# A node-feature aggregation kernel: the short superblock put first, the normalization and the start-up work put in another order, and the last sums cut into pieces

### Which function is being tuned?

```python
h = jnp.maximum(_layernorm(x, axis=-1), 0.0)                 # x: 6250 x 128
agg_src  = segment_sum(h[src], dst, num_segments=6250)       # 106250 edges, sorted by dst
agg_edge = segment_sum(edge_attr_128, dst, num_segments=6250)
out = x + relu(concat([h, agg_src, agg_edge], axis=1) @ W.T + b)
```

### What does the change do?

The short superblock of 36 groups comes first and the other sixteen of 48 follow, so the first item stands at tick 20 in place of 26, and the last superblock has 240 columns in place of 180. In the normalization `scales(c)` comes ahead of `statistics(c + 1)`, and `find_tiles` and the comparison of `near` are cut in two, with other work between. The base nodes come by a DMA from `dst` instead of a product and a copy, and the target rows are no longer converted by GpSimd; the conversion of the source rows moves behind the tenth of fourteen window gathers. TensorE turns the first keys and lanes ahead of the source rows and the weights. The keys of the second and third round, the checks and the clearing of the buffers are put at other ticks. The 98 products of the last superblock are spread over six ticks in place of two, with the final products between them; there are four late groups of final tiles in place of three, and the last of them has three tiles in place of two.

```diff
@@ -54,7 +55,9 @@
...
     NSB = -(-GROUPS // SBG)
-    SB_SIZE = [min(SBG, GROUPS - s * SBG) for s in range(NSB)]
+    SB_SIZE = [GROUPS - (NSB - 1) * SBG] + [SBG] * (NSB - 1)
+    SB_GROUP = [sum(SB_SIZE[:s]) for s in range(NSB + 1)]
     GCH = -(-GROUPS // P)
@@ -64,6 +67,12 @@
...
     HOTS = GROUPS // HB
+    SB_END = [SB_GROUP[s + 1] // 2 for s in range(NSB)]
+    def superblock(t):
+        s = next(s for s in range(NSB) if t < SB_END[s])
+        return s, t - SB_GROUP[s] // 2
     COUNT_BATCHES = 44
@@ -94,14 +103,14 @@
...
     LOW_STEP, HIGH_STEP, LOW_BACK = 90, 91, 48
-    LAST_TILE = (NSB - 1) * SBN // P
+    LAST_TILE = SB_GROUP[NSB - 1] * GN // P
     QUADS = [(q, min(q + 4, TILES)) for q in range(0, TILES, 4)]
...
-    FIRST_ITEM = SBP + 2
+    FIRST_ITEM = SB_END[0] + 2
     ITEM_AT = {}
@@ -123,11 +132,10 @@
...
     for s in range(NSB):
-        first = SBP * (s + 1) + 2
-        ticks = range(first, min(first + SBP - 3, PAIRS)) if s < NSB - 1 else range(PAIRS + 1, PAIRS + 3)
+        ticks = range(SB_END[s] + 2, min(SB_END[s + 1] - 1, PAIRS)) if s < NSB - 1 else range(PAIRS + 1, PAIRS + 7)
         for n, t in enumerate(ticks):
             SUM_AT[t] = (s, n * SUMS // len(ticks), (n + 1) * SUMS // len(ticks))
-        SUM_ADD_AT[min(SBP * (s + 2) + 1, PAIRS + 1) if s < NSB - 1 else PAIRS + 4] = s
+        SUM_ADD_AT[min(SB_END[s + 1] + 1, PAIRS + 1) if s < NSB - 1 else max(ticks) + 1] = s
@@ -171,8 +179,8 @@
...
-    AHEAD = max(SUM_AT)
-    assert FINALS[NQ - 1] == QUADS.index((LAST_TILE, LAST_TILE // 4 * 4 + 4)) and XL <= 3
+    AHEAD = PAIRS + 4
+    assert FINALS[NQ - 1] == QUADS.index((LAST_TILE, LAST_TILE // 4 * 4 + 4)) and XL <= 4
     assert ADD_TICK[needed_edges(FINALS[NQ - 1])] < AHEAD
@@ -400,7 +407,7 @@
...
         def final_bank(n):
-            return [cnt[0], made, cnt[1]][n - FIRST_LATE] if FIRST_LATE <= n < NQ else made
+            return [cnt[0], made, cnt[1], sums[NSB % 2]][n - FIRST_LATE] if FIRST_LATE <= n < NQ else made
@@ -431,6 +438,7 @@
...
             sp.dma_start(hx[0:LAST, TILES - 1, :], x[(TILES - 1) * P:nodes, :]).then_inc(s_x[CHUNKS - 1], 16)
+            sp.dma_start(base_i[0:1, 0:FULL], at(dst, 0, [[edges, 1], [BATCH, FULL]]), allow_slow_non_contiguous=True).then_inc(s_base, 16)
             sp.dma_start(rows_i[0:FULL, :], dst[0:FULL * BATCH].rearrange("(n e) -> n e", e=BATCH)).then_inc(s_dst, 16)
@@ -562,9 +570,7 @@
...
                 gather(win_s[:, c, :], from_src, start_i[:, c:c + 1], s_wins[rest])
-                if c == 0:
-                    pool.wait_ge(s_dst, 16)
-                    pool.tensor_copy(rows[0:FULL, :], rows_i[0:FULL, :]).then_inc(s_rowsf, 1)
+                if c == 4:
                     pool.wait_ge(s_src, 16)
@@ -669,14 +675,12 @@
...
                 high_part(c)
+            float_lanes(0)
+            for k in range(2):
+                copy_turned_h(k)
+            copy_lanes(0, cnt[1], 0)
             copy_idx()
-            for k in range(4):
-                copy_turned_h(k)
-            float_lanes(0)
-            for k in range(4, 6):
-                copy_turned_h(k)
-            copy_lanes(0, half[1], 3 * P)
-            for k in range(6, TURNED_EARLY):
+            for k in range(2, TURNED_EARLY):
                 copy_turned_h(k)
@@ -696,15 +700,15 @@
...
                     copy_turned_h(TURN_AT[t])
-                if t == 13:
+                if t == 9:
                     copy_rel()
-                if t == 40:
+                if t == 26:
                     float_lanes(1)
-                if t == 45:
+                if t == 38:
                     copy_lanes(1, made, 0)
-                if t == 47:
+                if t == 41:
                     float_lanes(2)
-                if t == 52:
+                if t == 53:
                     copy_lanes(2, made, 0)
@@ -733,13 +737,16 @@
...
-            def find_tiles():
+            def first_of_tiles():
                 dve.wait_ge(s_first, 32)
                 then(nc.vector.tensor_copy(firsts[:, :], first_tiles[:, :, 0]))
-                for c in range(FTC):
+            def find_tiles(c0, c1):
+                for c in range(c0, c1):
                     last = nc.vector.tensor_scalar(later[:, c, :], group5, firsts[:, c:c + 1], None, ALU.is_gt)
-                last.then_inc(s_later, 1)
+                if c1 == FTC:
+                    last.then_inc(s_later, 1)
@@ -747,11 +754,14 @@
...
             def rel_of_rows():
-                dve.wait_ge(s_rowsf, 1)
-                then(nc.vector.tensor_copy(lo[0:FULL, :], rows[0:FULL, :].rearrange("n (j e) -> n j e", j=J)[:, :, 0]))
+                dve.wait_ge(s_dst, 16)
+                then(nc.vector.tensor_copy(lo[0:FULL, :], rows_i[0:FULL, :].rearrange("n (j e) -> n j e", j=J)[:, :, 0]))
                 for j in range(J):
-                    r = rows[0:FULL, j * SPAN:(j + 1) * SPAN]
-                    nc.vector.tensor_scalar(r, r, lo[0:FULL, j:j + 1], None, ALU.subtract)
+                    span = slice(j * SPAN, (j + 1) * SPAN)
+                    last = nc.vector.tensor_scalar(rows[0:FULL, span], rows_i[0:FULL, span], lo[0:FULL, j:j + 1], None, ALU.subtract)
+                then(last)
+            def shift_of_rows():
                 then(nc.vector.tensor_tensor(spread[0:FULL, :].rearrange("n (j w) -> n j w", j=J),
@@ -762,11 +772,6 @@
...
-            def take_bases():
-                dve.wait_ge(s_relT, 1)
-                dve.wait_ge(s_relc, 3)
-                nc.vector.tensor_copy(base_i[0:1, 0:FULL], turned[1][0:1, 6 * FULL:7 * FULL]).then_inc(s_basec, 1)
             def statistics(c):
@@ -790,11 +795,13 @@
...
-            def find_starts():
-                for c in range(GCH):
+            def find_below(c0, c1):
+                for c in range(c0, c1):
                     dve.wait_ge(s_near[c], 16)
...
                 then(last)
+            def find_starts():
                 then(nc.vector.tensor_reduce(within[:, :], near_lt, AX, ALU.add))
@@ -975,22 +982,35 @@
...
-            find_tiles()
+            nc.vector.tensor_copy(iota_key[:, :, :], iota[:, 0:KEYW].unsqueeze(2).broadcast_to([P, KEYW, 2]))
+            first_of_tiles()
+            find_tiles(0, 4)
             statistics(0)
+            scales(0)
+            find_tiles(4, FTC)
+            statistics(1)
             index_tiles()
-            scales(0)
-            statistics(1)
-            nc.vector.tensor_copy(iota_key[:, :, :], iota[:, 0:KEYW].unsqueeze(2).broadcast_to([P, KEYW, 2]))
             for c in range(1, CHUNKS):
+                scales(c)
                 if c + 1 < CHUNKS:
                     statistics(c + 1)
-                scales(c)
-                low_part(c - 1)
+                if c <= 3:
+                    low_part(c - 1)
                 if c == 3:
+                    find_below(0, 4)
+                if c == 4:
+                    find_below(4, GCH)
                     find_starts()
-            low_part(CHUNKS - 1)
+                if c == 5:
+                    low_part(3)
+            low_part(4)
+            low_part(5)
             for part in range(4):
                 make_keys(0, part)
+            dve.wait_ge(s_base, 16)
+            for item in (("e", 0), ("e", COUNT_BATCHES), ("g", COUNT_BATCHES)):
+                base_of(*item)
+            low_part(CHUNKS - 1)
             copy_keys(0)
@@ -1011,31 +1031,30 @@
...
                     group_lanes(t // 2 + 1)
-                if t == 6:
+                if t == 3:
                     rel_of_rows()
-                if t == 16:
-                    take_bases()
-                    dve.wait_ge(s_basec, 1)
+                if t == 5:
+                    shift_of_rows()
+                if t == FIRST_ITEM - 2:
+                    dve.wait_ge(s_relc, 3)
                     dve.wait_ge(s_clear, 4)
-                if t == 28:
+                if t in KEYS_AT:
+                    make_keys(*KEYS_AT[t])
+                if t == 36:
+                    copy_keys(1)
+                if t == 51:
+                    copy_keys(2)
+                if t == 56:
                     check_spans()
-                if t == 30:
+                if t == 60:
                     check_spans_least()
-                if t == 32:
+                if t == 64:
                     check_windows()
-                if t == 34:
+                if t == 68:
                     check_tail()
-                if 36 <= t <= 39:
-                    make_keys(1, t - 36)
-                if t == 42:
-                    copy_keys(1)
-                if 43 <= t <= 46:
-                    make_keys(2, t - 43)
-                if t == 49:
-                    copy_keys(2)
-                if t in (64, 66, 68):
-                    check_keys((t - 64) // 2)
-                if t == 72:
+                if t in (70, 72, 74):
+                    check_keys((t - 70) // 2)
+                if t == 78:
                     raise_flag()
@@ -1112,13 +1131,11 @@
...
```

(48 more changed lines are left out.)

### What did one profiled run look like?

The page is one execution under the profiler, slowest core; times in us unless marked ns, Lnnn a source line. Parts: engine busy times, 40 slices in busy tenths (PEclk is TensorE's granted clock), DMA queues, the critical chain, the costliest instruction groups (busy, mean ns, idle before and its releaser), DMA issues.

```text
span 491.9 us, 14023 instructions
## 1 busy us (share of the span) xinstructions
PE 426.4 (87%) x5370; PEld 351.6 (71%) x5370; DVE 350.6 (71%) x941; ACT 302.1 (61%) x597; POOL 347.5 (71%) x340
## 2 busy tenths in 40 slices
PE   1005777799899999999999999999999999998995
PEld 1005535578688878887887788878887888887894
DVE  6994767797876877677777767777778678766611
ACT  8859874366875676466655755666567456664510
POOL 2647688777777877777777777777777777777700
PEclk9999958799999999999999999999999999999999
DMA  9876314456667676776776768767777686765211
GB/s 233 207 218 174 83 43 134 143 167 200 181 210 225 197 209 213 216 221 192 234 202 202 196 207 246 215 183 229 214 203 233 174 259 200 226 193 152 57 49 29
DMA packets 74555, 90.61 MB, mean 184 GB/s; under 512 B 7719, under 2 KB 69224, under 8 KB 74487
## 3 DMA queue, kind: packets, MB, share of 16 engines
q1 hardware_dynamic: 63767, 68.47, 46.2%
q0 software_dynamic: 10720, 21.20, 16.3%
HBM read 83.24 MB, written 6.40 MB: 182 GB/s over the span
## 4 chain that ended last, share of the span: by engine, by line
PE 68%; POOL 9%; DVE 8%; issue 5%; ACT 5%; DMA 3%; DVEq 1%; SPq 0%; ACTq 0%
PE bank L1203 27%; PE bank L1248 16%; PE bank L1164 10%; POOL gathered L550 8%; PE bank L1192 4%; PE bank L1222 2%; PE bank L1224 2%; PE bank L1179 2%; PE bank L1223 2%; ACT hx L625 2%; DVE hot L954 2%; ACT counts L695 2%; DMA counts<-in_dst,at_tile_i 1%; POOL counts L550 1%; PE bank L1129 1%
## 5 line engine op out<-in xcount | busy, mean ns | idle before, releaser
L550 POOL DMA_INDIRECT gathered<-h_dram,idx x300 | 314.7, 1049 | 92.4 <-issue 92.1
L695 ACT CAST counts<-bank 128x490 f16<-128x490 f32 x402 | 228.1, 575 | 97.6 <-PE bank L1248 87.5
L1203 PE MATMUL bank<-counts,h 128*128 128x240 f16 (+1 forms) x1666 | 223.9, 265 | 0.0
L1203 PEld LDWEIGHTS bank<-counts,h 128*128 128x128 f16 x1666 | 160.0, 97 | 14.8
L1248 PE MATMUL bank<-hot 128*128 128x245 f16 x804 | 157.7, 279 | 14.8 <-DVE hot L960 7.3
L954 DVE TENSOR_TENSOR hot<-key,iota_key 128x980 f16<-128x980 f16 x201 | 133.5, 664 | 34.1 <-PE bank L1248 31.9
L1248 PEld LDWEIGHTS bank<-hot 128*128 128x128 f16 x804 | 69.1, 101 | 48.2 <-issue 24.4
L960 DVE TENSOR_TENSOR hot<-lane,iota_lane 128x512 f16<-128x512 f16 x201 | 84.4, 420 | 0.0
L941 DVE TENSOR_TENSOR agg<-agg,bank 128x104 f32 x96 | 25.0, 261 | 64.1 <-PE bank L1192 52.8
L687 ACT COPY part<-bank 128x128 f32<-128x128 f32 x96 | 25.4, 265 | 66.8 <-PE bank L1164 46.0
L1164 PE MATMUL bank<-edge_rows,onehot 128*32 128x128 f32 x1662 | 61.6, 281 | 0.0
(11 more groups left out here) (140 smaller groups left out, 279.3 us busy)
## 6 DMA issues: line engine op xcount, KB each, us to landing
edge_rows<-in_edge_attr SPq DMA_DIRECT2D x69, 768.0 KB
gathered<-h_dram,idx POOLq DMA_INDIRECT x300
x_ring<-in_x SPq DMA_DIRECT2D x11, 256.0 KB
result<-x_ring SPq DMA_DIRECT2D x11, 256.0 KB, 2.5
hx<-in_x SPq DMA_DIRECT2D x6, 448.0 KB, 6.8
h_dram<-h SPq DMA_DIRECT2D x6, 448.0 KB
agg<-in_dst SPq DMA_DIRECT2D x1, 414.0 KB
gathered<-in_dst SPq DMA_DIRECT2D x1, 384.0 KB
```

The costliest lines, as they stand in the source:

```text
L550: pool.indirect_dma_start(out=dest, out_offset=None, in_=table, in_offset=bass.IndirectOffsetOnAxis(ap=index, axis=0)).then_inc(done, 16)
L695: nc.scalar.copy(counts[s % 2][:, :, 2 * GN * n:2 * GN * (n + 1)], cnt[t % 2][:, 0:2 * KEYW].rearrange("p (n a) -> p a n", a=TILES)).then_ ...
L1203: last = nc.tensor.matmul(sums[s % 2][:, 0:SB_SIZE[s] * GN], h16[:, n // 2, n % 2, :], counts[s % 2][:, n // 2, 0:SB_SIZE[s] * GN], start= ...
```

### How fast was the old version?

| | us |
|---|---|
| median of 3 runs | 492.98 |
| lowest to highest | 490.91 to 493.46 |
| the profiled execution, its own time | 493.72 |
| the profiled execution, its span | 491.9 |

### Did it help?

The edit cost 1.6% of the run time.

The changed kernel took 499.93 us (median of 4 runs, 498.93 to 501.82) against 491.95 us for the kernel before, measured beside it. The ratio is 1.0165, 95% interval 1.0118 to 1.0212: slower, and outside the range of the prediction.

What follows compares the result with a forecast made beforehand. The prediction took GpSimd's back-to-back gathers, for which TensorE waits at the end, to bound the kernel. Its terms, +0.6 + 2.6 - 1 - 2.5 us, came to about zero, giving 492.4 us, range 488 to 497 us.

Steps and rivals of the forecast that it cites:

- the first row gather stays within about 1 us of 53.26 us: Start of GpSimd's row gathers: net of later search and dropped conversion, likely 0.6 us later than 53.26 us.
- The windows: GpSimd's window gathers ahead of the first row gather: forecast to start near 33 us instead of 31.01.
- The conversion of 1.48 us: GpSimd's chain ahead of the first row gather: one conversion of 1.48 us drops out.
- the sum: Whole kernel: +0.6 + 2.6 - 1 - 2.5 us, about zero change.
- the end stands at a fixed distance behind the gathered batch: Kernel's end, behind the batch at 447.49 us: last superblock 2.6 us longer, less 1 and 2.5 us.
- the two returns: Near the end: about 1 us off the stage before, and 1.5 to 3 us from interleaving filling TensorE's gaps.
- what moves the first gather moves the end: GpSimd's back-to-back gathers from 53.26 us: the batch at 447.49 us follows the first row gather at a fixed distance.
- the short superblock first and the lighter early ticks bring TensorE some microseconds forward: TensorE ahead of the end: some microseconds earlier, none counted, since it would only wait longer for the gather.
- the term left at zero: TensorE's expected gain of some microseconds from the short first superblock and lighter early ticks, counted as nothing.
- The way to the other side that was named: Windows 4 us later, GpSimd's chain and longer last superblock paid in full: 497 us; slower by over 0.5% had chance 0.22.

### Why was the prediction wrong?

**The cause.** The short superblock first is what costs: alone, in the kernel before, it took 497.99 us against 492.84 (ratio 1.0115, 1.0090 to 1.0139), and the change with only this order undone took 491.59 us (0.9987, 0.9964 to 1.0011). Its price lies mainly in where the edge batches fall among the ends of the superblocks and the final products behind them. With nothing but the edge batches moved by two ticks, the kernel before took 498.99 us against 492.08 (ratio 1.0152, 1.0128 to 1.0176). With the short superblock first, every end moves by six ticks, and the edge batches, now from tick 20 on, are spread by 5.4 ticks instead of 5.3, so they stand at other distances from the ends.

**How it works.** An end of a superblock is the tick in which the next one starts. TensorE and VectorE walk through the ticks in order. In a tick with products of counts TensorE has some 0.7 us of work; VectorE needs 0.46 us (its two one-hots for two ticks take 0.92 us from start to start), and ScalarE copies the counts, 0.57 us a copy, one to a tick. For three ticks or so around the end of a superblock there are no such products (the bare ticks), and TensorE needs 0.22 us for a pair, so the other two set the pace. If an edge batch is summed there, its 24 products, 0.79 us, cover the gap. If instead its one-hots are made there, the gap grows. VectorE at the costliest such end of the changed kernel behind tick 130, tick 330:

```profile
402.29 0.66 DVE L961 TENSOR_TENSOR hot<-key,iota_key 128x980 f16<-128x980 f16 x1
402.87 0.55 DVE L897 TENSOR_TENSOR onehot<-rel,iota 128x384 f32<-128x384 f32 x1
403.33 0.26 DVE L922 TENSOR_TENSOR place<-iota,shift_in 128x104 f32<-128x104 f32 x1
403.51 0.42 DVE L967 TENSOR_TENSOR hot<-lane,iota_lane 128x512 f16<-128x512 f16 x1
```

and TensorE beside it:

```profile
401.44 0.38 PE L1264 MATMUL bank<-hot 128*128 128x245 f16 x2 [0.42 <-ACT counts L699]
401.66 0.57 PE L1219 MATMUL bank<-counts,h 128*128 128x240 f16 x4
402.07 0.39 PE L1264 MATMUL bank<-hot 128*128 128x245 f16 x2
402.29 0.68 PE L1219 MATMUL bank<-counts,h 128*128 128x240 f16 x5
403.99 0.40 PE L1264 MATMUL bank<-hot 128*128 128x245 f16 x2 [1.02 <-DVE hot L967]
```

TensorE has run ahead through the bare ticks, and the edge batch's one-hots, 0.64 us from 402.87 to 403.51 us, then stand between the two one-hots of the next pair; it waits 1.02 us. In the kernel before an edge batch is summed within one tick of every end from the second on; in the changed kernel the end shown has its edge batches two ticks ahead and four behind. From the starts of matmuls we estimate what an end costs from two ticks ahead to three behind, for ticks 138 to 360 of the kernel before, the changed one and the one with the edge batches two ticks later. With an edge batch within one tick of the end it is 0.7 to 1.4 us of idle time, 0.9 on average; with none it is 0.9 to 2.4 us, 1.5 on average.

The same happens in a second place, the fifth tick behind an end. The final products of four node tiles stand two ticks behind every other end or so, and VectorE has 1.4 us of work on their result. If the one-hots of an edge batch come right after it, the next pair is late. The changed kernel behind the end at tick 138, VectorE and then TensorE:

```profile
207.31 0.70 DVE L979 TENSOR_TENSOR bank<-bank,b_all 128x512 f32<-128x512 f32 x1 [2.34 <-PE bank L1240]
208.04 0.69 DVE L983 SCALAR_TENSOR_TENSOR x_ring<-bank,x_ring 128x512 f32<-128x512 f32 x1
...
209.23 0.55 DVE L897 TENSOR_TENSOR onehot<-rel,iota 128x384 f32<-128x384 f32 x1
...
209.87 0.42 DVE L967 TENSOR_TENSOR hot<-lane,iota_lane 128x512 f16<-128x512 f16 x1
```

```profile
210.35 0.40 PE L1264 MATMUL bank<-hot 128*128 128x245 f16 x2 [0.98 <-DVE hot L967]
```

By the same estimate the changed kernel has 5.1 us more idle time than the kernel before between ticks 138 and 360: 3.4 us at the ends and 2.7 us in the fifth ticks behind them, with a little less elsewhere. With the edge batches two ticks later and nothing else changed it is 6.2 us more: 2.8 us at the ends and 4.5 us in the fifth ticks.

**The ledger.** Idle time of TensorE is here an estimate, the time less what its matmuls take at their usual distance from start to start (0.102 us for 240 columns, and so on), from the starts in the traces; a tick's time is the start of ScalarE's copy of its counts. The differences between kernels hold to some 0.4 us, the level less well.

| kernel | tick 130 | idle, tick 130 to the last tick | last tick | end of the span |
|---|---|---|---|---|
| before | 188.7 us | 20.4 us | 469.8 us | 491.9 us |
| changed | 189.1 | 27.6 | 471.5 | 498.3 |
| order alone | 189.9 | 24.9 | 469.6 | 496.2 |
| edge batches two ticks later | 189.5 | 25.0 | 475.3 | 497.2 |
| all but the order | 186.1 | 21.2 | 468.7 | 490.6 |

The order puts 4.4 us of work behind the last tick: 2.5 us are 60 more columns in 98 products (60/240 x 98 x 0.102 us), the rest mostly final products that now wait for the last but one superblock. From the last tick to the end it is 26.8 us instead of 22.1. That is no loss as long as the last tick comes as much earlier; it came at 469.6 us with the order alone, and at 471.5 us with the whole change. The 7.2 us more idle time behind tick 130 in the changed kernel are, to within a microsecond, the loss of 6.4 us in the span. With the order alone it is 4.5 us; the other 2.7 us are mostly one wait of 2.56 us for a gather, which ended at 192.80 us.

**The other chain.** The gathers got slower too. The last of the twelve gathers for the batch at which TensorE waited at 447.49 us, in the kernel before and in the changed one, and the 300 full gathers of each (busy us, mean ns, idle time before them):

```profile
442.97 0.94 POOL L550 DMA_INDIRECT gathered<-h_dram,idx  x1 [0.30 <-issue]
446.47 0.97 POOL L558 DMA_INDIRECT gathered<-h_dram,idx  x1 [0.30 <-issue]
```

```profile
L550 POOL DMA_INDIRECT gathered<-h_dram,idx x300 | 314.7, 1049 | 92.4 <-issue 92.1
L558 POOL DMA_INDIRECT gathered<-h_dram,idx x300 | 319.9, 1066 | 91.4 <-issue 90.5
```

From the start of the first gather to the end of this one it was 390.7 us before and 394.3 us in the changed kernel; the gathers themselves took longer, not the time between them. In the five traces with the short superblock first this distance is 391.9 to 394.3 us, and in the four without it 388.9 to 390.7 us. Why the order does this is not shown. TensorE's sums started 3.6 us behind that gather's end in the kernel before; by that distance, an estimate, the rows of the changed kernel would be there at about 451.0 us, and at 449.1 us by the shortest such distance of that kernel, 1.7 us at the wait that ended at 192.80 us. So had TensorE come in time, some 1.7 to 3.5 us would have been lost all the same. With only the edge batches two ticks later the chain was not longer (389.0 us) and TensorE came to that batch at 452.64 us, 10.9 us behind the end of its last gather: that loss is TensorE's alone.

**Point by point.**

- That the first row gather stays within about 1 us of 53.26 us: right, it came at 53.17 us, in part by luck. The windows were forecast near 33 us and came at 33.14; the search ahead of them started at 16.56 us, not at 15.8. The conversion of 1.48 us fell out as forecast, and so did an idle stretch ahead of the first row gather, 1.27 us before and 0.30 us now, which was not in the sum.
- That the end stands at a fixed distance behind the gathered batch for which TensorE waited at 447.49 us, and that the distance changes by little: right, 44.9 us instead of 44.4; the sum had it 0.9 us shorter (2.6 more, 1 and 2.5 less), and no row stood behind the two returns. The longer last superblock costs nothing; a kernel with it, but with the ends and the items left alone, took 492.18 us (ratio 1.0007, 0.9986 to 1.0028).
- That what moves the first gather moves the end: this is the step that failed. It held only as long as TensorE arrived early enough to wait. In the kernel before it waited 1.17 us there, so the two chains were level to about a microsecond, and the middle of the kernel was not costed at all. TensorE came to that batch 5.9 us late, at 453.36 us, and found its rows there. Nor does the batch stand at a fixed distance behind the first gather, as the step assumed: the distance grew by 3.6 us.
- That the short superblock first and the lighter early ticks bring TensorE some microseconds forward, of which none was counted: the term left at zero was 5.9 us the other way. TensorE was 97 to 99% busy in the stretches of 100 us from 100 to 400 us of the kernel before, and the sum has no term for a change of that.
- The way to the other side that was named, windows 4 us later with GpSimd's chain and the longer last superblock paid in full, at 497 us, is not what happened: the windows came 2.1 us later and the first row gather not at all, the chain grew behind that, and from that batch to the end 0.5 us were added.

**The second loss.** The rest of the change cost nothing without the order (0.9987) and perhaps 0.5% with it: 1.0165 for the whole change, 1.0115 for the order alone, with intervals that overlap. TensorE then waited 4.5 us for gathers between 100 and 200 us. With only the checks put back to ticks 28 to 34 that wait was gone, and the kernel took 498.37 us (ratio 1.0118, 1.0093 to 1.0142). The fourth and fifth gathered batches took GpSimd 17.5 and 18.3 us in the changed kernel, 15.6 and 15.3 us with the checks put back, where instead the second took 18.7 us (16.4 in the changed kernel): the slow batches move with the checks. With only the gathered batches put back to their old ticks the wait went to 0.4 us, but another of 2.5 us ended at 290 us, and the kernel took 501.1 us (1.0167, 1.0131 to 1.0202).

**What stays open.** Putting the edge batches back at their old distances from the ends, and the gathered ones at their old ticks, brought the idle time between 200 and 370 us from 5.2 to 3.0 us (2.4 in the kernel before), but the kernel still took 497.42 us (1.0134, 1.0094 to 1.0174): TensorE then stood 3.15 us for a gather that ended at 381.18 us, 2.1 us later than in the kernel before; its sums started at 385.12 us. So with the short superblock first the gathers are the next limit. Why they take longer then is open, and whether any placing of the items makes this order pay was not tried. That the ends and the fifth ticks behind them explain the whole loss of the changed kernel is not shown either, as no run put the edge batches back without meeting the gathers.

### What carries over to other kernels?

Where engines walk through one list of ticks, each in order, a change of where the list starts moves every item against every gap, and the price is in the middle, where nothing was edited. Before you predict, list the ticks in which the busiest engine has little work, and those in which another engine has much, and see which engine sets the pace there and what falls into them. A wait of a microsecond at one place of a chain says that two chains are level there, not that one of them can be ignored: cost both. Work moved behind the end of the steady part is free only if the steady part gets shorter by as much, so check when it ends.

### What did the runs show of the hardware that was not expected?

After an idle wait of 3.15 us for a gather, in the kernel with the order alone and the batches moved back, TensorE's granted clock was 0.69 in the next 5 us: a part of them went at the lower of its two levels, 1.2 GHz. Five products of counts took 1.21 us there, where five take 0.67 us at the higher level, so the wait is paid again in part. After the wait of 2.5 us, in the changed kernel with the gathered batches put back, the clock was 0.66 in the 5 us from 290 us on; after the wait of 2.56 us that ended at 192.80 us in the changed kernel it stayed at 1.00.

GpSimd's indirect gathers of the same kind took from 0.94 us to 2.74 us each in the changed kernel. The slowest began at 110.44 us, during a reduction of VectorE for the checks, and ended at 113.18 us, 1.7 us behind the reduction's end. The gather and the reduction:

```profile
110.44 2.74 POOL L558 DMA_INDIRECT gathered<-h_dram,idx  x1 [0.30 <-issue]
```

```profile
109.71 1.74 DVE L844 TENSOR_REDUCE mx<-agg 69x4 f32<-69x1536 f32 x1
111.37 0.66 DVE L961 TENSOR_TENSOR hot<-key,iota_key 128x980 f16<-128x980 f16 x1
```

With the checks put back to their old ticks the slowest took 3.52 us and began at 82.74 us, during the same reduction, which then ran from 82.19 to 83.93 us.

The Trainium skill, in "SBUF — State Buffer", section "SBUF: two separate sides", says that VectorE and GpSimd share a pair of ports that is an exclusive lock, so one of the two can block the other for a whole instruction. The 2.74 us instead of 0.94 would fit that; that it was these ports, and which of VectorE's instructions held them, no run here shows.
